# A chain of graph layers: the second pass over the edges made in source order, the edge weights looked up in the third

## The chip, the cores and the metric

The kernel runs on one core of a Trainium2 chip. What is measured is the time of one execution on the device, in microseconds.

## The reference

Four graph layers follow each other over the same graph of 3,125 nodes with 128 features each and 50,000 edges `src -> dst`. After each layer the result is added to `x` and normalised over the features. Cut to the parts that matter:

```python
# layer 0: two mean aggregations
h  = relu(mean_over_edges(x[src] -> dst) @ W1l.T + b1 + x @ W1r.T)
x  = layernorm(x + mean_over_edges(h[src] -> dst) @ W2l.T + b2 + h @ W2r.T)
# layer 1: two rounds of messages, both ways along every edge, a two-layer net per edge
x  = layernorm(x + message_net(x, edge_features))
# layer 2: one mean per destination and edge type (6 types)
mean[n, t] = segment_sum(x[src], dst * 6 + type) / max(count[n, t], 1)
x  = layernorm(x + relu(norm(einsum('ntd,tdo->no', mean, W_l) + x @ W_r.sum(0) + b.sum(0)) * gamma + beta))
# layer 3: a plain sum over the edges
x  = layernorm(x + relu((x + segment_sum(x[src], dst)) @ W.T + b))
```

The kernel turns the mean of layer 2 into a weighted sum: a table holds `y[n, t] = x[n] @ W_l[t]`, the row of each edge is gathered from it, and the edge's weight is `1 / max(count[dst, type], 1)`.

## The kernel before, in words

All of it is written engine by engine: each of the five engines has one instruction stream, and semaphores order them. Nodes are kept as 25 blocks of 128. A first stage sorts the edges into 432 chunks of 128, by block of the destination and inside that in runs of 4 edges by block of the source. There are three passes over all chunks of the kind `Linear` (a, b, c), two message passes each with a backward part, and one pass of the kind `Expanded` (d). The order is: sort, pass a (aggregates `x` and the counts), small products (aggT, h1, h1T, own_o0), pass b (aggregates `h1`), o0, normalisation, products, message 0, backward 0, message 1, backward 1, products y and r2, pass c (aggregates weighted rows of `y`), normalisations, pass d (the sum of layer 3), the last product and normalisation.

A **Linear** pass takes 27 iterations of 8 pairs of chunks, 216 pairs. GpSimd gathers one chunk's 128 rows from a table in HBM per instruction (L761), up to 8 pairs ahead. VectorE makes for each chunk a one-hot of the destinations (`hot`, L1312), TensorE multiplies one-hot and gathered rows into PSUM (L1861, "sums"; a pair's product stands in `sum_ps[n % 2]`, one bank with two chunks), and VectorE adds it to the accumulator of the chunk's block in SBUF (`add`, L1300). `sums(n)` waits for the adds of pair n - 2, as the bank is free only then. At the end of each iteration VectorE reads the block numbers of the next 16 chunks into registers.

Pass b also finds the edge weights: TensorE transposes the one-hot of pair n + 1 (`indicator`, L1835), ScalarE evacuates it (L976), TensorE multiplies it with the 6 inverse counts of the block (L1857, the look-up, into the bank of the pair's sums beside them), and VectorE takes out of it the count of the edge's own type (L1328 with `types1h`, then the reduction L1331 into `cw`, "edge_weight"). Pass c uses the weight as a second operand of the one-hot (L1312, `is_equal` then multiply), so no step of its own scales anything.

The **Expanded** pass d gathers nothing from HBM by edge. Its phase 1 takes 126 groups of 128 runs in source order: SyncE loads the group's source positions (L637), VectorE makes a one-hot of the sources, TensorE multiplies it with a block of nodes in SBUF (L2006, 4 matmuls of a 128x128 result a group), ScalarE evacuates 128x512, and GpSimd scatters it as runs of 4 rows to HBM (`source_rows`). Phase 2 starts when all of it is stored: SyncE loads slots of 8 chunks (L641), VectorE makes the destination one-hots, and TensorE sums them into `total_ps`, which stays in PSUM for all 25 blocks (L2022), so nothing is added chunk by chunk. It needs the source positions per group, `lane_dram`. They are made by 126 gathers on GpSimd out of `list_dram` (L822), which was stored right after pass a (L591), by four transposes (the stage "lanes", L1990) and a store (L633); all of that stands ahead of pass c.

SP's stream in order: list stores, the table of `h1`, the message tables and loads, the table of `y` (L631), `lane_dram` (L633), pass d. GpSimd's stream: pass a, pass b, messages and backward parts, the 126 list gathers, pass c, pass d's scatters.

Of the kernel before, what the change touches and what calls it, by code (L numbers as in the profile page):

```python
# [16 lines left out]
P = 128  # L17
# [83 lines left out]
def gnn_kernel(nc, src, dst, etype, x, ea, wpack, rows, out):  # L101
    ctx = ExitStack()
    with ctx:
# [9 lines left out]
        h1_dram = nc.dram_tensor("table_h1", (NPAD, D), F32).ap()  # L113
# [242 lines left out]
        class Stage:  # L356
# [10 lines left out]
            ("h1T", GROUPS, "act"), ("own_o0", GROUPS, "act"), ("agg2T", GROUPS, "act"),  # L367
# [6 lines left out]
            ("x2T", GROUPS, "act"), ("y", 2 * NB, "act"), ("r2", GROUPS, "act"),  # L374
            ("lanes", RUN, "act"), ("hT", GROUPS, "act"),
# [27 lines left out]
        class Linear:  # L403

            def __init__(self, name, number, rows_dram, index, counts=False, weighted=False, weights=False,
                         stored=0):
                self.gathered0 = number * PER_PASS
                self.rows, self.index, self.counts, self.weighted = rows_dram, index, counts, weighted
                self.weights = weights
                if weights:  # L410
                    self.turned, self.turned_out = sem(name + "_turned"), sem(name + "_turned_out")
                    self.c6 = sem(name + "_c6")
# [10 lines left out]
        Y0 = [16 * SORT_ITERS] * SORT_GROUPS + [32]  # L423
        Y1 = [Y0[h] + 16 * len(range(h, NB, 8)) for h in range(8)]

        class Expanded:

            def __init__(self, name, nodes, number):
                self.nodes = nodes
                self.lanes_in, self.lanes_in0 = y_out, Y1  # L430
                self.sent, self.sent0 = gathered_into, number * PER_PASS
                self.rows_in = y_out
                self.rows_in0 = [Y1[s] + 16 * BACK_ITERS for s in range(SLOTS)]
                self.src_hot = sem(name + "_src_onehot")
                self.rows_mm = sem(name + "_rows_mm")
                self.rows_out = sem(name + "_rows_out")
                self.onehot = sem(name + "_onehot")
                self.mm = sem(name + "_mm")
        stored_half = [sem(f"stored_half{h}") for h in range(2)]

        class Message:

            def __init__(self, m, stored):
                self.m, self.stored = m, stored
                self.idx_ready = sem(f"m{m}_index_ready")
                self.gathered, self.gathered0 = gathered_into, (2 + m) * PER_PASS
# [13 lines left out]
                self.b_in, self.b_in0 = group_in, m * 16 * BACK_ITERS  # L460
# [61 lines left out]
        for p in [pass_a, pass_b, pass_c]:  # L522
            counters += [p.added, p.mm]
        counters += [pass_d.src_hot, pass_d.rows_mm, pass_d.rows_out, pass_d.mm]
        counters += [pass_b.turned_out, pass_b.c6]
# [8 lines left out]
        def _(sp):  # L534
# [97 lines left out]
            sp.wait_ge(S["lanes"].out, S["lanes"].end)  # L632
            sp.dma_start(lane_dram.rearrange("(g e) l -> g e l", e=RUN), lane_rows[0:NG, :, :]).then_inc(meta_in, 16)  # L633
            sp.wait_ge(meta_in, LISTED + 16)

            def load_lanes(p, i, g):
                sp.dma_start(lane_in[:, g, :], lanes_of_group[bass.ds(i * BACK_GROUPS + g, 1), :].to_broadcast([P, RUN * P]))\  # L637
                    .then_inc(p.lanes_in[g], 16)

            def load_rows(p, s, chunk):  # L640
                sp.dma_start(rows_in[:, s * SLOT:(s + 1) * SLOT, :], xs_chunks[:, bass.ds(chunk, SLOT), :])\  # L641
                    .then_inc(p.rows_in[s], 16)

            def expanded(p):
                for g in range(BACK_GROUPS):
                    load_lanes(p, 0, g)
                with sp.Fori(0, BACK_ITERS - 1) as j:
                    for g in range(BACK_GROUPS):
                        sp.wait_ge(p.src_hot, START + j * BACK_GROUPS + (g + 1))
                        load_lanes(p, j + 1, g)  # L650
                sp.wait_ge(p.src_hot, START + NG)
                for g in range(BACK_GROUPS):
                    sp.wait_ge(p.sent[g], p.sent0 + 16 * BACK_ITERS)
                for s in range(SLOTS):
                    load_rows(p, s, s * SLOT)
                with sp.Fori(0, WIDE_ITERS - 1) as j:
                    for s in range(SLOTS):
                        sp.wait_ge(p.mm, START + j * WIDE_PAIRS + (SLOT // 2) * (s + 1))
                        load_rows(p, s, (j + 1) * WIDE + s * SLOT)

# [12 lines left out]
        def _(pool):  # L673
# [141 lines left out]
            linear(pass_a)  # L815
            linear(pass_b)
            for L in layers:
                message(L)
                runs_by_source(L)
            pool.wait_ge(meta_in, LISTED)  # L820
            for g in range(NG):
                pool.indirect_dma_start(  # L822
                    out=src_lanes[:, g * RUN:(g + 1) * RUN], out_offset=None, in_=list_dram,
                    in_offset=bass.IndirectOffsetOnAxis(ap=run_idx[:, g:g + 1], axis=0)).then_inc(lanes_in_order, 16)
            for h in range(8):
                pool.wait_ge(y_out[h], Y1[h])
            linear(pass_c)

            def expanded(p):
                for g in range(NG):  # L830
# [5 lines left out]
                        in_=src_rows_sb[:, n, :], in_offset=None).then_inc(p.sent[n], 16)  # L836

# [4 lines left out]
        def _(act):  # L842
# [127 lines left out]
            act.wait_ge(tables, STORED)  # L970
            evacuate("own_o0", nD)

            def indicator_out(p, n, count):
                act.wait_ge(p.turned, count + 1)
                act.wait_ge(p.mm, START + count - 3)
                act.activation(ot_sb[:, n % 4, :], tr_ps[n % 2][:, 0:2 * P], ACT.Copy).then_inc(p.turned_out, 1)  # L976

            indicator_out(pass_b, 0, 0)
            with act.Fori(0, ITERS) as i:
                for n in range(PAIRS):  # L980
                    indicator_out(pass_b, n + 1, i * PAIRS + (n + 1))
            evacuate("agg2T", nC)
# [53 lines left out]
            st = S["lanes"]  # L1036
            for e in range(RUN):
                act.wait_ge(st.mm, st.mm0 + e + 1)
                act.activation(lane_rows[0:NG, e, :], banks[e][0:NG, 0:P], ACT.Copy).then_inc(st.out, 1)
            norm(2)  # L1040
            norm(3)

            def expanded(p):
                with act.Fori(0, BACK_ITERS) as i:
                    for g in range(BACK_GROUPS):
                        act.wait_ge(p.rows_mm, START + i * BACK_GROUPS + (g + 1))
                        act.wait_ge(p.sent[g], i * 16 + p.sent0)
# [9 lines left out]
        def _(dve):  # L1057
# [249 lines left out]
            def linear(p):  # L1307
# [33 lines left out]
                if p is pass_b:  # L1341
                    dve.wait_ge(S["aggT"].out, S["aggT"].end)
# [743 lines left out]
```

## Time and profile before

| | us |
|---|---|
| median of three runs | 4915.79 |
| the three runs | 4912.67 to 4920.4 |
| the profiled execution | 4882.18 |
| its span | 4880.4 |
| pass b, from its first gather to the multiply by the inverse degrees | 1416.1 to 2006.8 |
| pass c, from its first gather to its last add | 3906.8 to 4462.1 |
| pass d, from its first load to its last add | 4508.2 to 4816.2 |

TensorE is busy 73% of the span, GpSimd 62%, VectorE 54%, ScalarE 24%. Each is an average over stages with different limits, so every stage is read from its own window of the timeline. "PEclk" is the clock granted to TensorE as a share of 2.4 GHz. In a row of the timeline the number in brackets is the idle time of that engine before it, with what ended it. In the trace the names of the buffers in SBUF are all "arena".

### The profile page before, as it was taken

How to read it: one execution, taken by the hardware profiler on the slowest of the kernel's cores; microseconds unless marked ns; L12 is line 12 of the kernel's file. 1: busy time of each engine (PE TensorE's matmuls, PEld its weight loads, DVE VectorE, ACT ScalarE, POOL GpSimd, SP SyncE). 2: the span in 40 equal slices, each digit the busy share in tenths (PEclk: the TensorE clock that was granted, in tenths of full speed). 3: DMA queues.
4: the chain of work that ended last, by engine and by line, in shares of the span. 5: the costliest groups of instructions: out<-in, count | busy, mean ns of one | idle time of the engine just before them, and what ended most of it. 6: DMA issues, size and time to landing. Idle time of an engine off the chain costs nothing.

```text
span 4880.4 us, 87232 instructions
## 1 busy us (share of the span) xinstructions
PE 3554.8 (73%) x19274; PEld 2837.3 (58%) x19275; DVE 2621.6 (54%) x8615; ACT 1167.5 (24%) x2765; POOL 3029.4 (62%) x3120
## 2 busy tenths in 40 slices
PE   6986665888889999677777686777668844442877
PEld 4765554777768888545554664555456533331775
DVE  6333335665515555577777447777744144445355
ACT  2321110000011111333333663333356300001411
POOL 0157777777717777277777546777657777773720
PEclk9999895555555555688888898888889655555997
DMA  9234333222311111467777656777765211113983
GB/s 296 64 105 133 130 124 80 52 53 53 50 28 50 52 53 52 53 171 187 189 186 169 169 132 179 188 190 189 174 164 140 83 53 52 52 53 36 400 277 98
DMA packets 599153, 605.04 MB, mean 124 GB/s; under 512 B 119729, under 2 KB 492954, under 8 KB 598953
## 3 DMA queue, kind: packets, MB, share of 16 engines
q0 software_dynamic: 138432, 353.24, 27.3%
q1 hardware_dynamic: 460650, 250.91, 19.4%
q8 instruction: 37, 0.61, 0.0%
q14 instruction: 34, 0.28, 0.0%
HBM read 401.59 MB, written 202.32 MB: 124 GB/s over the span
## 4 chain that ended last, share of the span: by engine, by line
PE 32%; issue 17%; POOL 17%; DVE 14%; DMA 12%; DVEq 5%; ACT 2%; POOLq 0%; ACTq 0%; SPq 0%
PE psum L1861 10%; POOL records L755 7%; POOL arena L761 5%; DMA arena<-table_y,gather_index_ring 4%; DVE arena L1300 3%; PE psum L1853 3%; DMA arena<-src_local_by_group 3%; POOL arena L822 2%; DVEq L1303 2%; PE psum L1857 2%; DVE arena L1396 2%; DVE arena L1383 2%; DMA arena<-backward_messages,run_of_lane 2%; PE psum L2022 2%; PE psum L1835 2%
## 5 line engine op out<-in xcount | busy, mean ns | idle before, releaser
L761 POOL DMA_INDIRECT arena<-table_uw,gather_index_ring x864 | 875.4, 1013 | 489.3 <-issue 237.5
L1861 PE MATMUL psum<-arena 128*128 128x128 f32 x2592 | 925.6, 478 | 292.9 <-DMA arena<-table_y,gather_index_ring 274.7
L1300 DVE TENSOR_TENSOR arena<-arena,psum 128x128 f32 (+1 forms) x2412 | 691.6, 287 | 779.2 <-PE psum L1861 487.0
L1861 PEld LDWEIGHTS psum<-arena 128*128 128x128 f32 x2592 | 671.0, 329 | 351.2 <-DVE arena L1300 271.2
L761 POOL DMA_INDIRECT arena<-table_h,gather_index_ring x432 | 408.4, 945 | 240.6 <-issue 112.5
L761 POOL DMA_INDIRECT arena<-x_in_rows,gather_index_ring x432 | 425.4, 985 | 139.2 <-issue 115.1
L755 POOL DMA_INDIRECT records<-arena,sort_index_ring x392 | 381.8, 974 | 199.6 <-issue 118.5
L761 POOL DMA_INDIRECT arena<-table_y,gather_index_ring x432 | 409.5, 948 | 131.7 <-issue 100.3
L1891 PE MATMUL psum<-arena 128*128 128x128 f32 x1728 | 332.1, 319 | 176.4 <-ACT arena L1009 159.0
L1881 PE MATMUL psum<-arena 128*128 x2592 | 455.1, 317 | 0.0
L1891 PEld LDWEIGHTS psum<-arena 128*128 128x128 f32 x1728 | 247.1, 206 | 270.7 <-DVE arena L1300 234.6
L1873 PE MATMUL psum<-ident,arena 128*128 128x128 f32 x868 | 214.9, 336 | 220.2 <-issue 117.2
L1001 ACT ACTIVATE arena<-psum 128x256 bf16<-128x256 f32 x434 | 166.3, 383 | 803.7 <-PE psum L1873 795.2
L1881 PEld LDWEIGHTS psum<-arena 128*128 128x128 bf16 x2592 | 285.0, 110 | 107.7 <-issue 0.2
L1916 PE MATMUL psum<-arena 128*128 128x128 f32 x2016 | 281.4, 290 | 76.1 <-ACT arena L870 49.0
L810 POOL DMA_INDIRECT arena<-backward_messages,run_of_lane x252 | 250.2, 993 | 137.4 <-issue 67.4
L1383 DVE TENSOR_TENSOR arena<-arena 128x512 f32<-128x512 f32 x432 | 297.5, 689 | 38.0 <-DMA arena<-table_uw,gather_index_ring 30.8
L1643 PE MATMUL psum<-arena 128*128 128x256 f32 x784 | 213.6, 419 | 136.0 <-DVE arena L1196 97.2
L1916 PEld LDWEIGHTS psum<-arena 128*128 128x128 f32 x2016 | 247.9, 195 | 109.6 <-ACT arena L870 77.9
L1396 DVE TENSOR_TENSOR arena<-arena,psum 128x512 f32<-128x512 f32 x432 | 294.3, 681 | 26.6 <-PE psum L1881 25.5
L1009 ACT ACTIVATE arena<-arena 128x512 f32<-128x512 f32 x432 | 269.4, 624 | 86.6 <-DVE arena L1396 86.5
L1873 PEld LDWEIGHTS psum<-ident,arena 128*128 128x128 f32 x868 | 111.8, 163 | 286.3 <-issue 161.1
(290 smaller groups left out, 5937.9 us busy)
## 6 DMA issues: line engine op xcount, KB each, us to landing
backward_messages<-arena SPq DMA_DIRECT2D x108, 516.0 KB
arena<-records SPq DMA_DIRECT2D x108, 512.0 KB
arena<-src_local_by_group SPq DMA_DIRECT2D x126, 256.0 KB, 8.4
source_rows<-arena SPq DMA_DIRECT2D x1, 27648.0 KB
arena<-source_rows SPq DMA_DIRECT2D x54, 512.0 KB, 4.6
arena<-table_uw,gather_index_ring POOLq DMA_INDIRECT x864
arena<-ea_in_rows SPq DMA_DIRECT2D x98, 128.0 KB, 2.2
table_y<-arena SPq DMA_DIRECT2D x25, 384.0 KB, 3.1
```

Of the source, the lines that this page charges most:

```text
L755: pool.indirect_dma_start(out=rec_dram, out_offset=bass.IndirectOffsetOnAxis(ap=srow[:, e:e + 1], axis=0), in_=staging[:, e, :], in_offset ...
L761: pool.indirect_dma_start(out=gat_sb[:, n, k, 0:wide], out_offset=None, in_=rows, in_offset=bass.IndirectOffsetOnAxis(ap=gring[:, 2 * n + ...
L810: pool.indirect_dma_start(out=hb_in[:, g % BACK_GROUPS, :], out_offset=None, in_=hb_runs, in_offset=bass.IndirectOffsetOnAxis(ap=run_idx[: ...
L1009: act.activation(hid[:, n, :, 0:2 * D], pre[:, n % 2, :, :], ACT.Relu).then_inc(L.relu, 1)
L1300: dve.tensor_tensor(slot, slot, ps, ALU.add).then_inc(p_added, 1)
L1383: dve.tensor_tensor(pre[:, n % 2, :, :].rearrange("p k (d f) -> p k d f", d=2), gat_sb[:, n, :, :].rearrange("p k (d f) -> p k d f", d=2), ...
L1396: dve.tensor_tensor(pre[:, n % 2, :, :], pre[:, n % 2, :, :], pre_ps[n % 4][:, :].rearrange("p (k f) -> p k f", k=2), ALU.add).then_inc(L. ...
L1861: last = pe.matmul(sum_ps[n % 2][:, k * 256:k * 256 + D], onehot[:, n % 4, k, :], gat_sb[:, n, k, 0:D], start=True, stop=True)
L1873: last = pe.transpose(tr_ps[n % 2][:, k * P:(k + 1) * P], onehot[:, n % 4, k, :], ident[:, :])
L1881: last = pe.matmul(pre_ps[n % 4][:, k * 2 * D:(k + 1) * 2 * D], ot_bf[:, n % 4, k * P:(k + 1) * P], piece[:, bass.ds(blks[2 * n + k], 1), ...
L1891: last = pe.matmul(sum_ps[n % 2][:, k * D:(k + 1) * D], onehot[:, n % 4, k, :], hid[:, n, k, 0:D], start=True, stop=True)
L1916: last = pe.matmul(banks[g][:, 0:D], back_hot[:, (2 * g + e // 2) % 7, e % 2, :], hb_rows[:, g, e, 0:D], start=e == 0, stop=e == RUN - 1)
```

## The change: what it does

Pass b becomes an `Expanded` pass like d, with the nodes of `h1` (`nD`) as its source. The table of `h1` in HBM and its store go away. The 126 list gathers, the stage "lanes" and the store of `lane_dram` are moved from ahead of pass c to right behind pass a, on GpSimd, TensorE, ScalarE and SyncE. VectorE adds `x` to own_o0 (now in `nC`) after the pass and multiplies the sums by the inverse degrees straight out of PSUM, seven instructions.

The weights are now found inside pass c. Its one-hots carry no weight. For pair n TensorE runs `indicator(n + 2)`, `look_up(n + 1)` and `sums(n)`, VectorE `add(n - 1)`, `weigh(n + 1)` and `hot(n + 3)`, and ScalarE `scale(n)`, which multiplies the gathered rows in place, and the evacuation of the indicator n + 2. `sums(n)` waits for `scaled(n)` instead of the gather; `look_up(n + 1)` waits for the adds of pair n - 1, because it writes into the bank of those sums. At an iteration's start stands `look_up(0)`, and VectorE's `weigh(0)` behind its block numbers. `types1h` is computed again by four VectorE instructions ahead of pass c.

```diff
-        h1_dram = nc.dram_tensor("table_h1", (NPAD, D), F32).ap()
...
         pass_a = Linear("a", 0, x, srcidx, counts=True)
-        pass_b = Linear("b", 1, h1_dram, srcidx, weights=True, stored=STORED)
-        layers = [Message(0, 3 * STORED), Message(1, 5 * STORED)]
-        pass_c = Linear("c", 4, y_dram, yidx, weighted=True, stored=5 * STORED)
-        pass_d = Expanded("d", nA, 5)
+        pass_b = Expanded("b", nD, 0, SORTED)
+        layers = [Message(0, 2 * STORED), Message(1, 4 * STORED)]
+        pass_c = Linear("c", 3, y_dram, yidx, weighted=True, stored=4 * STORED)
+        pass_d = Expanded("d", nA, 3, Y1)
...
-            for g0, g1 in TABLE_PARTS:
-                b = slice(4 * g0, min(4 * g1, NB))
-                sp.wait_ge(S["h1"].out, S["h1"].out0 + g1)
-                sp.dma_start(h1_dram.rearrange("(b p) f -> p b f", p=P)[:, b, :], nD[:, b, :]).then_inc(tables, 16)
...
+            expanded(pass_b)
...
+            linear(pass_a)
+            pool.wait_ge(meta_in, LISTED)
+            for g in range(NG):
+                pool.indirect_dma_start(
+                    out=src_lanes[:, g * RUN:(g + 1) * RUN], out_offset=None, in_=list_dram,
+                    in_offset=bass.IndirectOffsetOnAxis(ap=run_idx[:, g:g + 1], axis=0)).then_inc(lanes_in_order, 16)
+            expanded(pass_b)
+            for L in layers:
+                message(L)
+                runs_by_source(L)
+            for h in range(8):
+                pool.wait_ge(y_out[h], Y1[h])
+            linear(pass_c)
...
-            act.wait_ge(tables, STORED)
-            evacuate("own_o0", nD)
+            evacuate("own_o0", nC)
...
+            evacuate("agg2T", nB)
             norm(0)
...
+            def weighted(p):
+                def indicator_out(n, count):
+                    act.wait_ge(p.turned, count + 1)
+                    act.wait_ge(p.looked, START + count - 3)
+                    act.activation(ot_sb[:, n % 4, :], tr_ps[n % 2][:, 0:2 * P], ACT.Copy).then_inc(p.turned_out, 1)
+
+                def scale(i, n):
+                    act.wait_ge(p.c6, START + i * BODY + (2 * n + 2))
+                    act.wait_ge(p.gathered[n], i * 32 + (p.gathered0 + 32))
+                    for k in range(2):
+                        last = act.activation(gat_sb[:, n, k, 0:D], gat_sb[:, n, k, 0:D], ACT.Copy,
+                                              scale=cw[:, bass.ds(i * BODY + (2 * n + k), 1)])
+                    last.then_inc(p.scaled, 1)
+
+                indicator_out(0, 0)
+                indicator_out(1, 1)
+                with act.Fori(0, ITERS) as i:
+                    for n in range(PAIRS):
+                        scale(i, n)
+                        indicator_out(n + 2, i * PAIRS + (n + 2))
+
+            weighted(pass_c)
...
-                                                 cw[:, bass.ds(col, 1)] if p.weighted else None, ALU.is_equal,
-                                                 *([ALU.mult] if p.weighted else []))
+                                                 None, ALU.is_equal)
...
+                def weigh(i, n):
+                    dve.wait_ge(p.looked, START + i * PAIRS + (n + 1))
+                    dve.wait_ge(p.c6, START + i * BODY + 2 * n)
+                    dve.tensor_tensor(c6, sum_ps[n % 2].rearrange("p (k f) -> p k f", k=2)[:, :, D:ACCW],
+                                      types1h[:, bass.ds(i * BODY + 2 * n, 2), :], ALU.mult).then_inc(p.c6, 1)
+                    dve.wait_ge(p.c6, START + i * BODY + (2 * n + 1))
+                    dve.tensor_reduce(cw[:, bass.ds(i * BODY + 2 * n, 2)], c6, AX_X, ALU.add).then_inc(p.c6, 1)
+
                 def add(i, n, blks):
...
                             add(i, n - 1, blks)
+                        if p.weighted and n < PAIRS - 1:
+                            weigh(i, n + 1)
                         if n == 2 and p is pass_a:
                             take_fields(i + 1, i * 16 + 32)
...
+            expanded(pass_b)
+            dve.wait_ge(S["own_o0"].out, S["own_o0"].end)
+            link(dve.tensor_tensor(nC, nC, nA, ALU.add))
+            for g in range(GROUPS):
+                b = slice(blocks_of(g)[0], blocks_of(g)[-1] + 1)
+                dve.tensor_tensor(acc[:, b, 0:D],
+                                  total_ps[:, 512 * g:512 * g + width(g)].rearrange("p (b f) -> p b f", f=D),
+                                  invdeg[:, b].unsqueeze(2).to_broadcast([P, len(blocks_of(g)), D]), ALU.mult)\
+                    .then_inc(ready["agg2T"], 1)
+            norm(0, nA, sum_of("o0", nC), ready["x1T"])
...
+            every = slice(0, NCH)
+            row_f, src_f = hid_at[:, 0:NCH], hid_at[:, NCH:2 * NCH]
+            link(dve.tensor_copy(row_f, yidx[:, every]))
+            link(dve.tensor_copy(src_f, srcidx[:, every]))
+            link(dve.scalar_tensor_tensor(out=row_f, in0=src_f, scalar=-float(TYPES), in1=row_f,
+                                          op0=ALU.mult, op1=ALU.add))
+            link(dve.tensor_tensor(types1h[:, every, :], row_f.unsqueeze(2).to_broadcast([P, NCH, TYPES]),
+                                   iota_t[:, :].unsqueeze(1).to_broadcast([P, NCH, TYPES]), ALU.is_equal))
+            linear(pass_c)
...
+                    pe.wait_ge(p.turned_out, START + i * PAIRS + (n + 1))
+                    pe.wait_ge(p.added, START + i * BODY + 2 * (n - 1))
+                    for k in range(2):
+                        last = pe.matmul(sum_ps[n % 2][:, k * 256 + D:k * 256 + ACCW],
+                                         ot_sb[:, n % 4, k * P:(k + 1) * P],
+                                         icnt[:, bass.ds(blks[2 * n + k], 1), :].rearrange("p a t -> p (a t)"),
+                                         start=True, stop=True)
+                    last.then_inc(p.looked, 1)
+
+                indicator(0, 0)
+                indicator(1, 1)
                 with pe.Fori(0, ITERS) as i:
-                    blks = block_numbers(i) if p.weights else None
+                    blks = block_numbers(i)
+                    look_up(i, 0, blks)
                     for n in range(PAIRS):
-                        if p.weights:
...
-                        pe.wait_ge(p.onehot, i * PAIRS + (n + 1))
+                        indicator(n + 2, i * PAIRS + (n + 2))
+                        if n < PAIRS - 1:
+                            look_up(i, n + 1, blks)
+                        pe.wait_ge(p.scaled, i * PAIRS + (n + 1))
                         pe.wait_ge(p.added, START + i * BODY + 2 * (n - 1))
-                        pe.wait_ge(p.gathered[n], i * 32 + (p.gathered0 + 32))
...
-                                          ot_sb[:, n % 4, k * P:(k + 1) * P],
-                                          icnt[:, bass.ds(blks[2 * n + k], 1), :].rearrange("p a t -> p (a t)"),
-                                          start=True, stop=True)
                             last = pe.matmul(sum_ps[n % 2][:, k * 256:k * 256 + D], onehot[:, n % 4, k, :],
                                              gat_sb[:, n, k, 0:D], start=True, stop=True)
                         last.then_inc(p.mm, 1)
...
-            linear(pass_b)
-            turn("agg2T", acc, ready["agg2T"])
...
-            linear(pass_c)
...
+            expanded(pass_b)
+            turn("agg2T", acc, ready["agg2T"])
...
+            pe.wait_ge(S["r2"].out, S["r2"].end)
+            weighted(pass_c)
```

## Rows read from the trace of the kernel before

**Rows 1.** Windows; columns: stretch, us, busy PE, PEld, DVE, ACT, POOL, PEclk, DMA, GB/s.
```profile
1456.00:2007.00 551.00, 509.37 (x2162) 452.55 (x2162) 291.04 (x1356) 83.38 (x217) 393.35 (x416) 0.50 0.23 50
3906.00:4464.00 558.00, 259.49 (x868) 200.95 (x868) 243.38 (x920) 1.05 (x5) 410.02 (x433) 0.50 0.23 51
4508.00:4680.00 172.00, 133.73 (x1008) 127.94 (x1008) 64.67 (x128) 75.32 (x126) 122.98 (x125) 0.91 0.99 381
4690.00:4816.00 126.00, 111.56 (x864) 101.73 (x864) 100.51 (x431) 0.00 (x0) 0.00 (x0) 0.99 0.79 218
```

**Rows 2.** Instructions of L761, table y: ns min/median/max, first to last start.
```profile
L761 POOL DMA_INDIRECT arena<-table_y,gather_index_ring x432: 940/944/1030, 3906.8 to 4446.7; - x144
```

**Rows 3.** Timeline (start, us, engine, line, operation): the list and its gathers.
```profile
1359.77 0.29 SPq L591 DMA_DIRECT2D src_local_by_run<-arena  x1
...
3743.63 0.95 POOL L822 DMA_INDIRECT arena<-src_local_by_run,run_of_lane  x1 [0.30 <-issue]
...
3908.76 1.13 PE L1990 MATMUL psum<-ident,arena 128*126 128x128 f32 x4 [21.29 <-DMA arena<-src_local_by_run,run_of_lane]
...
3910.23 0.36 SPq L633 DMA_DIRECT2D src_local_by_group<-arena  x1
```

**Rows 4.** Page, part 6 (last number: us from issue to landing).
```profile
table_y<-arena SPq DMA_DIRECT2D x25, 384.0 KB, 3.1
```

**Rows 5.** Timeline: ends of the second pass's two neighbours, and the last pass.
```profile
1452.63 3.49 DVE L1347 TENSOR_TENSOR arena<-arena 128x3200 f32<-128x3200 f32 x1 [83.12 <-ACT arena L849]
...
2006.78 3.90 DVE L1520 TENSOR_TENSOR arena<-arena,inv_degree 128x512 f32<-128x512 f32 x7
...
4508.16 51.28 SPq L637 DMA_DIRECT2D arena<-src_local_by_group  x47
...
4685.32 26.34 SPq L641 DMA_DIRECT2D arena<-source_rows  x15
...
4812.27 3.88 DVE L1594 TENSOR_TENSOR arena<-psum,arena 128x512 f32<-128x512 f32 x7 [1.53 <-PE psum L2022]
```

**Rows 6.** Timeline: ahead of the third pass, and its last pair.
```profile
3822.45 31.35 SPq L631 DMA_DIRECT2D table_y<-arena  x25
...
3887.51 0.28 ACT L849 ACTIVATE arena<-psum 128x128 f32<-128x128 f32 x1 [0.85 <-PE psum L1817]
...
4461.40 0.71 DVE L1300 TENSOR_TENSOR arena<-arena,psum 128x128 f32 x2 [1.83 <-PE psum L1861]
```

**Rows 7.** Timeline: one pair of the third pass.
```profile
4103.58 1.19 PE L1861 MATMUL psum<-arena 128*128 128x128 f32 x4 [1.25 <-DMA arena<-table_y,gather_index_ring]
...
4105.02 0.73 DVE L1300 TENSOR_TENSOR arena<-arena,psum 128x128 f32 x2 [1.20 <-PE psum L1861]
```

**Rows 8.** Timeline: a pair of the second pass with its look-up.
```profile
1970.07 0.59 PE L1857 MATMUL psum<-inv_type_count,arena 128*128 x2 [0.98 <-DVE arena L1300]
...
1970.51 0.77 PE L1861 MATMUL psum<-arena 128*128 128x128 f32 x2
...
1971.08 0.43 PE L1857 MATMUL psum<-inv_type_count,arena 128*128 x2
...
1971.36 0.78 PE L1861 MATMUL psum<-arena 128*128 128x128 f32 x2
...
1972.39 0.17 DVE L1328 TENSOR_TENSOR arena<-psum,arena 128x12 f32<-128x12 f32 x1 [1.93 <-PE psum L1861]
...
1972.68 0.17 DVE L1331 TENSOR_REDUCE edge_weight<-arena 128x12 f32 x1
```

**Rows 9.** Timeline: the second pass where an iteration ends, and a scaling.
```profile
1714.74 0.72 DVE L1300 TENSOR_TENSOR arena<-arena,psum 128x128 f32 x2
...
1717.02 0.48 DVE L1312 TENSOR_SCALAR arena<-iota,dst_local 128x128 f32<-128x128 f32 x2 [1.48 <-issue]
...
1717.56 0.69 PE L1835 MATMUL psum<-ident,arena 128*128 128x128 f32 x2 [1.02 <-DVE arena L1312]
...
3718.84 0.69 ACT L862 ACTIVATE arena<-iota,arena 128x128 f32<-128x128 f32 x2
```

More of the change, by code:

```diff
@@ L373, in gnn_kernel @@
             ("ah1", GROUPS, "act"), ("o1", GROUPS, "dve"),
[L374 to L375 removed]
+            ("x2T", GROUPS, "act"), ("y", 2 * NB, "act"), ("r2", GROUPS, "act"), ("hT", GROUPS, "act"),
             ("o3", GROUPS, "act")]}
@@ L631, in _ @@
                 sp.dma_start(y_v[:, b, :], y_ring[:, b % 8, :]).then_inc(y_out[b % 8], 16)
[L632 to L659, printed above, removed]
             sp.wait_ge(ready["hT"], GROUPS)
@@ L1035, in _ @@
             evacuate("r2", nC)
[L1036 to L1039, printed above, removed]
+            def weighted(p):
[17 more added lines that the diff above has]
+            weighted(pass_c)
             norm(2)
             norm(3)
[L1043 to L1047, printed above, removed]
-                        act.activation(src_rows_sb[:, g, :], banks[g], ACT.Copy).then_inc(p.rows_out, 1)
             expanded(pass_d)
@@ L1340, in linear @@
                     list_half(gring, p.index, h, h * HALF, p.idx_ready)
-                if p is pass_b:
-                    dve.wait_ge(S["aggT"].out, S["aggT"].end)
                 clear(p)
-                if p is pass_b:
-                    dve.wait_ge(S["own_o0"].out, S["own_o0"].end)
-                    link(dve.tensor_tensor(nD, nD, nA, ALU.add))
-                hot(0, 0)
-                ahead = 2 if p.weights else 1
-                if p.weights:
-                    hot(0, 1)
+                ahead = 3 if p.weighted else 1
+                for n in range(ahead):
+                    hot(0, n)
                 with dve.Fori(0, ITERS) as i:
                     blks = block_numbers(i)
+                    if p.weighted:
+                        weigh(i, 0)
                     for n in range(PAIRS):
@@ L1936, in _, with emit_lanes, expanded @@
             node_rows("own_o0", [(nB, W("w2r"))], R("b2"))
-            linear(pass_b)
+            def emit_lanes(e, bank):
+                return pe.transpose(bank[0:NG, 0:P], src_lanes.rearrange("p (g e) -> p e g", e=RUN)[:, e, :],
+                                    ident[:, :])
+            pe.wait_ge(lanes_in_order, 16 * NG)
+            groups("lanes", emit_lanes)
+            pe.wait_ge(S["lanes"].out, S["lanes"].end)
+            def expanded(p):
+                with pe.Fori(0, BACK_ITERS) as i:
+                    blks = nc.values_load_multi_w_load_instructions(
+                        group_row[0:1, bass.ds(BACK_LAG + i * BACK_GROUPS, BACK_GROUPS)], engines=PE_ENGINE,
+                        min_val=0, max_val=NB - 1, skip_runtime_bounds_check_because="a group's block")[1]
+                    for g in range(BACK_GROUPS):
+                        pe.wait_ge(p.src_hot, START + i * BACK_GROUPS + (g + 1))
+                        pe.wait_ge(p.rows_out, START + i * BACK_GROUPS + (g - 6))
+                        for e in range(RUN):
+                            last = pe.matmul(banks[g][:, e * D:(e + 1) * D], src_hot[:, g, e * P:(e + 1) * P],
+                                             p.nodes[:, bass.ds(blks[g], 1), :].rearrange("p a f -> p (a f)"),
+                                             start=True, stop=True)
+                        last.then_inc(p.rows_mm, 1)
+                pe.wait_ge(acc_clear, clears[p])
+                with pe.Fori(0, WIDE_ITERS) as i:
+                    for s in range(SLOTS):
+                        blks = nc.values_load_multi_w_load_instructions(
+                            blkrow[0:1, bass.ds(i * WIDE + s * SLOT, SLOT)], engines=PE_ENGINE, min_val=0, max_val=NB - 1,
+                            skip_runtime_bounds_check_because="a chunk's block is a count of at most NB - 1 blocks")[1]
+                        pe.wait_ge(p.rows_in[s], i * 16 + (p.rows_in0[s] + 16))
+                        for c in range(0, SLOT, 2):
+                            n = (SLOT * s + c) // 2
+                            pe.wait_ge(p.onehot, i * WIDE_PAIRS + (n + 1))
+                            for k in range(2):
+                                at = total_ps.rearrange("p (b f) -> p b f", b=NB)[:, bass.ds(blks[c + k], 1), :]
+                                last = pe.matmul(at.rearrange("p a f -> p (a f)"), onehot[:, n % 4, k, :],
+                                                 rows_in[:, s * SLOT + c + k, :], start=False, stop=False,
+                                                 skip_group_check=True)
+                            last.then_inc(p.mm, 1)
```

201 lines of the change are left out of this document (88 added, 113 removed).

## The prediction

> **What bounds the kernel now.** I read the windows by stage first, because the page's shares are averages over stages with different limits. In pass b and in pass c TensorE is granted 0.50, its 1.2 GHz level, and in the two phases of pass d 0.91 and 0.99, nearly its 2.4 GHz level [rows 1]. Pass b has TensorE busy 509 of 551 us, pass c only 259 of 558. What sets the pace of c is read from its gathers: 432 of them, 0.94 us each, with 0.30 us of issue between [rows 2, 3]. That is 1.25 us a chunk, 2.50 a pair, 540 us in all, against 555 us from its first gather to its last add (4461.40 + 0.71) [rows 2, 6]. TensorE's sums are the waiting side ("1.25 <-DMA arena<-table_y") [rows 7]. So c is bound by GpSimd's issue with TensorE half idle, and b is GpSimd and a nearly full slow TensorE together. Pass d is bound otherwise: in phase 1 the DMA engines are busy 0.99 of the time, in phase 2 TensorE 112 of 126 us [rows 1]. The change puts d's form in b's place and loads b's look-up onto c. Two sums follow, one for each.
>
> **Stage b, the new pass.** Pass d as it is now: from its first load at 4508.16 to the first of the adds behind it at 4812.27 is 304.1 us, of which phase 1 takes 177.2 (to 4685.32) [rows 5]. I take it over unchanged: the work is the same, only the nodes differ.
>
> What stands ahead of it is moved work. The list is stored at 1359.77 + 0.29, and a store of this kind lands in 3.1 us [rows 3, 4], so GpSimd, done with pass a by then, starts its 126 gathers near 1363. At the old place the first starts at 3743.63 and the transposes behind the last start at 3908.76, 165.1 us [rows 3]; so here they start at 1528.1, the store of the lanes is issued 1.5 us later (3910.23 against 3908.76) and lands 3.1 later, at 1532.7. The products aggT to own_o0 hide the gathers only until about 1452.6, where VectorE's add for own_o0 begins [rows 5]; the other 75 us lie bare, with TensorE idle. At the old place r2 ended at 3887.8 and the transposes at 3908.8, so just 21 us of the same gathers were bare, behind backward 1 and y [rows 3, 6].
>
> Then 1532.7 + 304.1 = 1836.8, and the add of x to own_o0 (3.49 us for 3,200 elements [rows 5]), which now stands behind the pass: 1840.3 where the multiplies start. Before, they started at 2006.78 [rows 5]: −166.5. The seven multiplies read PSUM, as the seven adds after pass d do in about the same time (3.88 against 3.90 [rows 5]): 0. The transposes behind them start at the full clock instead of half: −1.5, an estimate. The table of h1 was stored beside other products: 0. Stage b: **−168**. Bounds: if the gathers share DMA with nothing and start at once, −3; if phase 1 is slowed or the lanes land later, +10.
>
> **Stage c, the start.** TensorE no longer waits for the lanes, so it starts at 3887.8 [rows 6] instead of 3910. The table of y is issued by 3853.8 and lands by 3857 [rows 4, 6], and GpSimd, its list gathers gone, begins there: 30 us ahead, with 8 pairs of room, so the first rows are in. Recomputing the types is 3 x 432 + 2,592 elements on VectorE, at the 1.09 ns of 3.49 us for 3,200 [rows 5] 4.3 us; it lies under the products y and r2, which don't use VectorE, and costs 4.3 if that cover were gone. From TensorE's start to the first sums: transposes 0.69 [rows 9], evacuation about 0.4 (128x128 took 0.28 [rows 6], this is twice as wide) and its hand-overs, look-up 0.72, VectorE's two steps and the scaling (below): 3.5 us. First sums at 3891.3.
>
> **Stage c, the loop.** The look-up writes into the bank of the sums, so there is a ring that was not there: sums(n − 1), adds(n − 1), look_up(n + 1), sums(n). From the start of a pair's sums to the start of its adds: 4103.58 to 4105.02, 1.44 us. The two adds: 0.73 [rows 7], 0.72 as a rule [rows 9]. From VectorE's end to TensorE's start: 1717.02 + 0.48 to 1717.56, 0.06 [rows 9]. The two look-ups: the first 0.44 until what is next starts (1970.07 to 1970.51), the second 0.28 (1971.08 to 1971.36) [rows 8]: 0.72. Sum **2.94 us a pair**, against 2.50 for the gathers. So GpSimd, the bound so far, falls behind the ring and waits.
>
> Two more branches must fit in 2.94. VectorE: after its adds it waits for the look-up (0.06 + 0.72 and about 0.25 of hand-over), weighs (1972.39 to 1972.68, 0.29, and 0.17 [rows 8]), makes two one-hots (0.48 [rows 9]): 1.97 from the adds' end, when the next adds are due 2.94 − 0.72 = 2.22 after it. It fits, by 0.25. Weight: look-up's end, 0.25, 0.46, then two activations of 128x128, 0.69 by the like ones [rows 9], and two hand-overs: 1.6 us, which lies beside sums(n) and indicator(n + 3) and is due 2.94 after sums(n) started. It fits. ScalarE does 0.69 + 0.4 a pair.
>
> At an iteration's end sums(7) needs no look-up before it and comes 1.19 + 0.69 = 1.88 after sums(6) [rows 7, 9]. But sums(0) of the next must wait for adds(7) (1.44), VectorE's block numbers (1714.74 to 1717.02, 2.28 from the adds' start [rows 9]), weigh 0.46, scale 0.69, hand-overs 0.1: 4.97. Together 6.85 where two regular pairs are 5.88: +0.97 an iteration. 8 x 2.94 + 0.97 = 24.5; x 27 = 661.5, less 2.8 in the last, which ends with its adds. End 3891.3 + 661.5 − 2.8 = 4550.0 against 4462.1: **+88**.
>
> Bounds a pair: below, a look-up of two at 0.285 each (0.57): 2.79, −32 us; above, the hand-over from sums to VectorE as long as in pass b (1970.51 to 1972.39, less the 0.28 of the look-up between: 1.60 [rows 8]): 3.10, +35; with VectorE's branch over by as much again, 3.25, +67.
>
> **Sum.** −168 + 88 = −80 from here on, as all behind it only shifts. Against the profiled 4882.2 that is 4802; the median of the runs is 4915.8, 0.7% above the profiled execution, so I subtract from the median: **4836 us**, −1.6%.
>
> **Rivals.**
>
> *The clock of c is released.* In c TensorE's work nearly doubles: transposes, look-ups and sums are 0.69 + 0.72 + 1.19 = 2.6 of 2.94 us. If it were granted its 2.4 GHz level, the ring would fall to about 1.44 − 0.6 + 0.72 + 0.06 + 0.36 = 2.0, under the gathers' 2.50, and c would end near 3857 + 540 + 27 x 0.6 = 4413, 49 earlier than before: total −217, 4699. Against it: pass b did the same work with TensorE busy 92% and stayed at 0.50 [rows 1]. 6%. The Trainium skill (TensorE: Matmul & The Clock Gate, Part 1) says that the throttled state is the default and that activity releases it, which would make this the outcome; by that rule the time would be 4699, and the row of pass b does not bear it out.
>
> *The ring is longer than it looks (slower).* The gain of b is spent when c takes 80 us more than forecast, that is 0.37 us a pair: 3.31 instead of 2.94. VectorE's branch has only 0.25 to spare, and after each overrun adds(n) is late, then the look-up. Were all in series (1.44 + 0.72 + 0.06 + 0.72 + 0.25 + 0.46 + 0.69 + 0.1 = 4.44), c would take 324 more: 5160. For it: each term crosses engines and the slack is thin. Against it: sums(n) and the weighing of n + 1 have no tie. 8%, with half of it between 4916 and 5000.
>
> *The new pass b runs at half clock (slower).* It stands behind a stretch in which TensorE idles 75 us. At 0.50 one of its matmuls takes 0.30 (1.19 for four [rows 7]), eight a group 2.4 us against 1.37 now: +125 in phase 1, and in phase 2 four a pair, 216 x 1.19 = 257 against 122: +100 or more. Net about +145, 5061. Against it: pass d follows normalisations with TensorE idle too, and was granted 0.91 [rows 1]. 4%.
>
> *The ring does not bind,* as the look-up's wait is met beside the transposes and c keeps the gathers' pace: total −210, within the first rival's time. 3%.
>
> **How the numbers follow.** Forecast case, 79%: 2.79 to 3.25 a pair, 4794 to 4903. Rivals 6, 8, 4, 3%. The range for 8 in 10 runs from 4775 to 4895. About 0.2%, 10 us, is what a measurement of this kernel tells from no change. Faster 0.88, within it 0.03, slower 0.09.
>
> **What would show it.** No table of h1; pass b in two windows of about 177 and 127 us at a clock over 0.9, ahead of it some 75 us with an idle TensorE. In c a granted 0.50, look-ups whose wait ends with VectorE's L1300 adds, sums that wait for nothing long, GpSimd's gathers waiting for TensorE in every pair, 24.5 us an iteration, the last add near 4382 on the scale of the new trace. Wrong if the sums wait for ScalarE's scaling, if adds wait on VectorE's own one-hots, or if the clock differs in b or c.

## The result, and the profile after

The changed kernel takes 4864.15 us (median of six runs, 4861.8 to 4884.65), the kernel before beside it 4915.16 us (median of six, 4893.29 to 4927.56). The ratio is 0.9912, 95% interval 0.9888 to 0.9935: 51 us less between the medians, 43 us by the ratio. The forecast was 80 us less, 4836 us, range 4775 to 4895. The direction and the mechanism hold; pass c took 28 us longer than forecast.

The profiled execution took 4862.66 us (span 4860.8), only 20 us less than the one of the kernel before (4882.18), which lies 33 us under the median of its kernel's six runs. What is behind that is told with the first experiment.

By stages, in windows of the changed kernel (columns as in [rows 1]):

```profile
1534.00:1710.00 176.00, 131.14 (x1008) 126.41 (x1008) 67.84 (x135) 75.30 (x126) 127.43 (x126) 0.89 0.97 372
1712.00:1838.00 126.00, 111.83 (x864) 101.98 (x864) 97.05 (x425) 0.00 (x0) 0.00 (x0) 0.97 0.81 225
3748.00:4440.00 692.00, 576.61 (x2164) 452.09 (x2164) 296.54 (x1352) 227.79 (x650) 393.32 (x416) 0.50 0.20 39
```

The new pass b is pass d over again: nearly the full clock, DMA at 0.97 in phase 1. Pass c stays at 0.50, and its TensorE is now busy 577 us where it was 259.

Stage b in the timeline:

```profile
1365.78 1.19 POOL L824 DMA_INDIRECT arena<-src_local_by_run,run_of_lane  x1 [21.48 <-DMA src_local_by_run<-arena]
...
1528.33 1.13 PE L1975 MATMUL psum<-ident,arena 128*126 128x128 f32 x4 [72.59 <-DMA arena<-src_local_by_run,run_of_lane]
...
1532.28 38.03 SPq L597 DMA_DIRECT2D arena<-src_local_by_group  x37
...
1712.38 45.77 SPq L601 DMA_DIRECT2D arena<-source_rows  x24
...
1837.69 3.49 DVE L1556 TENSOR_TENSOR arena<-arena 128x3200 f32<-128x3200 f32 x1 [1.53 <-PE psum L2005]
1841.22 3.88 DVE L1559 TENSOR_TENSOR arena<-psum,inv_degree 128x512 f32<-128x512 f32 x7
```

TensorE waits 72.59 us for the list gathers, bare as forecast. The multiplies start at 1841.2 where they started at 2006.8 [rows 5]: 165.6 us earlier.

Pass c: the end of r2, the first look-up, and the last adds.

```profile
3747.72 0.28 ACT L846 ACTIVATE arena<-psum 128x128 f32<-128x128 f32 x1 [0.85 <-PE psum L1840]
...
3749.84 1.01 PE L1881 MATMUL psum<-inv_type_count,arena 128*128 x4 [0.68 <-ACT arena L1040]
...
4438.33 0.29 DVE L1310 TENSOR_TENSOR arena<-arena,psum 128x128 f32 x1
```

From the end of r2 (3748.0) to the last add (4438.6) 690.6 us pass, where 574.3 did (3887.8 to 4462.1, [rows 6]): +116.3 instead of the forecast +88. An iteration takes 25.49 us, as its first look-up and the next iteration's show:

```profile
4055.66 1.01 PE L1881 MATMUL psum<-inv_type_count,arena 128*128 x4 [0.76 <-DVE arena L1310]
...
4081.15 1.01 PE L1881 MATMUL psum<-inv_type_count,arena 128*128 x4 [0.72 <-DVE arena L1310]
```

One pair of it on TensorE (L1874 transposes, L1881 look-ups, L1899 sums), then on VectorE (L1310 adds, L1336 and L1339 weighing, L1322 one-hots):

```profile
4064.29 1.02 PE L1881 MATMUL psum<-inv_type_count,arena 128*128 x4
4065.16 1.20 PE L1899 MATMUL psum<-arena 128*128 128x128 f32 x4
4066.53 0.69 PE L1874 MATMUL psum<-ident,arena 128*128 128x128 f32 x2 [0.17 <-DVE arena L1322]
4067.37 1.02 PE L1881 MATMUL psum<-inv_type_count,arena 128*128 x4
4068.24 1.20 PE L1899 MATMUL psum<-arena 128*128 128x128 f32 x4
```

```profile
4063.43 0.72 DVE L1310 TENSOR_TENSOR arena<-arena,psum 128x128 f32 x2
4065.57 0.17 DVE L1336 TENSOR_TENSOR arena<-psum,arena 128x12 f32<-128x12 f32 x1 [1.42 <-PE psum L1881]
4065.86 0.17 DVE L1339 TENSOR_REDUCE edge_weight<-arena 128x12 f32 x1
4066.00 0.48 DVE L1322 TENSOR_SCALAR arena<-iota,dst_local 128x128 f32<-128x128 f32 x2
4066.51 0.72 DVE L1310 TENSOR_TENSOR arena<-arena,psum 128x128 f32 x2
```

A pair takes 3.08 us (4065.16 to 4068.24), not 2.94. The ring as forecast is there: sums at 4065.16, their adds at 4066.51 (1.35), adds done at 4067.23 (0.72), look-up at 4067.37 (0.14), next sums at 4068.24 (0.87). And VectorE has no idle time ahead of its adds: 0.72 adds, 1.42 waiting for the look-up, 0.43 to the one-hots, 0.51 to the adds is 3.08 again. These are two loops of the same length, so the trace alone can't say which one binds. In each iteration GpSimd stands still once, until sums free its rows (the page gives 188.9 us of its wait to them):

```profile
4066.50 0.94 POOL L758 DMA_INDIRECT arena<-table_y,gather_index_ring  x1 [0.30 <-issue]
4073.28 0.94 POOL L758 DMA_INDIRECT arena<-table_y,gather_index_ring  x1 [5.84 <-PE psum L1899]
```

### The profile page after: what moved, and what is told of

Read it like the earlier page. It is cut to its first block, busy times and chain, and to the rows that moved or that the text cites. A ratio compares the mean times of both kernels' runs of the same rounds, so it can differ in the third digit from the quotient of the medians.

```text
span 4860.8 us, 90365 instructions
## 1 busy us (share of the span) xinstructions
PE 3621.3 (75%) x20284; PEld 2876.1 (59%) x20285; DVE 2552.3 (53%) x8257; ACT 1385.7 (29%) x3324; POOL 2742.3 (56%) x2814
## 4 chain that ended last, share of the span: by engine, by line
PE 30%; issue 19%; POOL 18%; DVE 14%; DMA 11%; DVEq 5%; ACT 3%; POOLq 0%; ACTq 0%; SPq 0%
POOL records L752 7%; POOL arena L758 5%; PE psum L1865 4%; PE psum L2005 4%; DMA arena<-table_uw,gather_index_ring 4%; PE psum L1881 3%; DVE arena L1310 3%; PE psum L1862 3%; POOL arena L824 2%; DMA arena<-backward_messages,run_of_lane 2%; DMA source_rows<-arena,run_written_by_lane 2%; DVEq L1313 2%; POOL source_rows L817 2%; PE psum L1874 2%; POOL arena L807 1%
## 5 line engine op out<-in xcount | busy, mean ns | idle before, releaser
L758 POOL DMA_INDIRECT arena<-table_uw,gather_index_ring x864 | 873.1, 1011 | 630.7 <-DVE gather_index_ring L1305 330.3
L1310 DVE TENSOR_TENSOR arena<-arena,psum 128x128 f32 (+1 forms) x1980 | 568.5, 287 | 474.5 <-PE psum L1865 163.6
L758 POOL DMA_INDIRECT arena<-table_y,gather_index_ring x432 | 408.4, 945 | 410.9 <-PE psum L1899 188.9
L1928 PE MATMUL psum<-arena 128*128 128x128 f32 x1728 | 339.7, 324 | 192.4 <-ACT arena L1008 183.9
L1918 PE MATMUL psum<-arena 128*128 x2592 | 460.8, 320 | 0.0
L1928 PEld LDWEIGHTS psum<-arena 128*128 128x128 f32 x1728 | 252.1, 210 | 286.7 <-DVE arena L1310 244.7
L1989 PE MATMUL psum<-arena 128*128 x2016 | 264.1, 295 | 117.0 <-DVE arena L1541 83.2
L817 POOL DMA_INDIRECT source_rows<-arena,run_written_by_lane x252 | 255.0, 1012 | 165.4 <-ACT arena L978 99.6
L1953 PE MATMUL psum<-arena 128*128 128x128 f32 x2016 | 280.7, 291 | 76.4 <-ACT arena L867 54.0
L1865 PE MATMUL psum<-arena 128*128 128x128 f32 x864 | 333.5, 490 | 0.0
L1989 PEld LDWEIGHTS psum<-arena 128*128 128x128 f32 x2016 | 253.9, 209 | 127.5 <-issue 127.2
L1541 DVE TENSOR_SCALAR arena<-arena,lane_number 128x512 f32<-128x512 f32 x252 | 127.8, 507 | 361.5 <-DMA arena<-src_local_by_group 310.6
L1953 PEld LDWEIGHTS psum<-arena 128*128 128x128 f32 x2016 | 249.5, 196 | 107.6 <-ACT arena L867 79.8
```

What stands on the lines that cost most here:

```text
L758: pool.indirect_dma_start(out=gat_sb[:, n, k, 0:wide], out_offset=None, in_=rows, in_offset=bass.IndirectOffsetOnAxis(ap=gring[:, 2 * n + ...
L817: pool.indirect_dma_start(out=xs_dram, out_offset=bass.IndirectOffsetOnAxis(ap=run_to[:, g:g + 1], axis=0), in_=src_rows_sb[:, n, :], in_o ...
L1310: dve.tensor_tensor(slot, slot, ps, ALU.add).then_inc(p_added, 1)
L1865: last = pe.matmul(sum_ps[n % 2][:, k * 256:k * 256 + D], onehot[:, n % 4, k, :], gat_sb[:, n, k, 0:D], start=True, stop=True)
L1918: last = pe.matmul(pre_ps[n % 4][:, k * 2 * D:(k + 1) * 2 * D], ot_bf[:, n % 4, k * P:(k + 1) * P], piece[:, bass.ds(blks[2 * n + k], 1), ...
L1928: last = pe.matmul(sum_ps[n % 2][:, k * D:(k + 1) * D], onehot[:, n % 4, k, :], hid[:, n, k, 0:D], start=True, stop=True)
```

## The experiments

Each ratio is to the kernel before on the same chip, with its 95% interval in brackets; the median of the kernel before there was 4885.6 us for the first four experiments and 4869.1 us for the others, so times in us are compared within each of these groups only, and ratios across them.

**The message passes, twice.** Between stage b and pass c, 26 us were lost: 165.6 us ahead at the multiplies, 139.8 at the end of r2. 25 of them went in the two message passes, whose code did not change: 618.7 and 621.6 us from first to last gather, where the kernel before has 610.5 and 604.8. The first and the last gather of the two together (backward 0 lies between them), in the kernel before and in the changed one:

```profile
L761 POOL DMA_INDIRECT arena<-table_uw,gather_index_ring x864: 940/946/1487, 2075.4 to 3548.8; - x173
```

```profile
L758 POOL DMA_INDIRECT arena<-table_uw,gather_index_ring x864: 940/946/1493, 1909.2 to 3409.0; - x173
```

> The kernel before, unchanged, profiled once more. In its first profile the two message passes took 610.5 and 604.8 us from first to last gather, in the changed kernel's 618.7 and 621.6. If this is something that the change does (another layout of the tables in HBM), this profile shows about 605 to 611 again. If it is how executions differ, one or both passes take 615 to 625 here and the span lies nearer to 4900 than to 4880.

The profile of the kernel before, taken once more (4890.89 us), shows 607.7 and 612.3 us.

> The changed kernel with the table of h1 declared and stored as before, though nobody reads it, so that the later tables lie where they lay. Theory of the layout: the message passes come back to 605 to 611 us, 4864 - 25 = 4839. Rival, executions differ: the message passes stay within 612 to 625 and the time within 8 us of the changed kernel's 4864; the store itself is hidden under products.

The edit: `table_h1` is declared again ahead of the other tables, and SP stores it as before.

```diff
+            for g0, g1 in TABLE_PARTS:
+                b = slice(4 * g0, min(4 * g1, NB))
+                sp.wait_ge(S["h1"].out, S["h1"].out0 + g1)
+                sp.dma_start(h1_dram.rearrange("(b p) f -> p b f", p=P)[:, b, :], nD[:, b, :]).then_inc(tables, 16)
```

Message passes of 607.8 and 613.4 us, median 4839.52 us, ratio 0.9911 [0.9884, 0.9938] where the change has 0.9912. The passes did come back to about 610, and the time is the 4839 of the layout theory, but both came so without the table too: 610.8 and 609.2 us and 4839.35 us in the next run. Over the seven kernels after the changed one the fourteen passes took 606.7 to 615.4, mean 610.4, against 608.8 for the four of before. So the layout does nothing.

The rival, that executions differ, is not the whole of it either, for it was not that one execution. All six runs of the changed kernel (4861.8 to 4884.65) lie above all eight of table_kept and hot_first (4829.0 to 4850.19), and the medians differ by 25 us, as much as the message passes do; of the six runs of the kernel before beside them five (4912.67 to 4927.56) lie above all seven beside these experiments (4861.25 to 4894.15). What was measured in the first comparison was 25 to 30 us longer, with either kernel, while the first profile of the kernel before, at 4882.18, was not. That the message passes were what was longer in all these runs is likely and not shown, since only one execution there was profiled; why they were is open. The comparison by ratio, 0.9912 there and 0.9911 here, is untouched by it. Without the 25 us the stages give −165.6 + 116.3 = −49, the medians −51.

**VectorE's order alone.**

> In pass c VectorE makes the one-hots of pair n + 3 before it weighs pair n + 1, so they lie under the wait for the look-up. Theory A, both loops are equally long (the ring of the bank 1.37 + 0.72 + 0.14 + 0.87 = 3.10, VectorE's own order 0.72 + 1.42 + 0.46 + 0.48 = 3.08): VectorE's order falls to 2.6, the ring holds, 3.05 to 3.10 us a pair, time within 8 us of 4864. Theory B, VectorE's order alone made 3.08 of the forecast 2.94: 2.94 a pair, 30 us less, 4834.

Added behind `add(i, n - 1, blks)`; the old places of `weigh` and `hot` go for pass c:

```diff
+                        if p.weighted:
+                            hot(i, n + ahead)
+                            if n < PAIRS - 1:
+                                weigh(i, n + 1)
```

Ratio 0.9905 [0.9880, 0.9930], and the adds of c run from 3725.26 to 4409.9, 684.6 us, in the changed kernel from 3753.90 to 4438.6, 684.7. VectorE now waits ahead of its adds, and the look-up still ends its wait with them:

```profile
4057.98 1.01 PE L1884 MATMUL psum<-inv_type_count,arena 128*128 x4 [0.58 <-DVE arena L1310]
4058.85 1.20 PE L1902 MATMUL psum<-arena 128*128 128x128 f32 x4
4059.84 0.64 PE L1877 MATMUL psum<-ident,arena 128*128 128x128 f32 x2
4061.05 1.01 PE L1884 MATMUL psum<-inv_type_count,arena 128*128 x4 [0.58 <-DVE arena L1310]
4061.92 0.56 PE L1902 MATMUL psum<-arena 128*128 128x128 f32 x1
```

```profile
4060.20 0.71 DVE L1310 TENSOR_TENSOR arena<-arena,psum 128x128 f32 x2 [0.46 <-PE psum L1902]
```

3.07 us a pair. Theory A is borne out: the ring holds by itself.

**The bank alone.**

> In pass c the look-up writes into banks 2 and 3, which are free, and waits for the weighing of pair n - 1 instead of the adds of pair n - 1. Theory, the shared bank makes the ring: inside an iteration the pairs go at TensorE's own 2.4 or the gathers' 2.5 us, the iteration's end keeps its 5.2 us, so 7 x 2.4 + 5.2 = 22 us an iteration instead of 25.5, 27 times: 95 us less, about 4769. Rival 1, TensorE's work at half clock is the bound (0.69 + 1.02 + 1.20 = 2.91 a pair in busy time): 24.5 an iteration, 27 us less, 4837. Rival 2, the gathers are the bound already: no gain, 4864.

```diff
-                    pe.wait_ge(p.added, START + i * BODY + 2 * (n - 1))
+                    pe.wait_ge(p.c6, START + i * BODY + (2 * n - 3))
                     for k in range(2):
-                        last = pe.matmul(sum_ps[n % 2][:, k * 256 + D:k * 256 + ACCW],
+                        last = pe.matmul(pre_ps[n % 2][:, k * 256 + D:k * 256 + ACCW],
```

(`weigh` reads `pre_ps` likewise. The bank and the wait change together, as the wait is there only for the bank.) Ratio 0.9736 [0.9710, 0.9761], 4760.11 us: 1.76% of 4885.6, 86 us below the change. The first rival (4837) and the second (4864) are far off; the theory had 4769. From the first adds to the last it is 606.2 us (3731.83 to 4338.1), where the changed kernel has 684.7. A pair falls to 2.57, not to the 2.4 or 2.5 expected, and an iteration from 25.5 to 22.5 (look-ups at 4019.97 and 4042.53). What holds it at 2.57 is the transposes' wait for one-hots:

```profile
4029.50 0.69 PE L1874 MATMUL psum<-ident,arena 128*128 128x128 f32 x2 [0.17 <-DVE arena L1322]
4029.98 0.86 PE L1881 MATMUL psum<-inv_type_count,arena 128*128 x4
4030.70 1.20 PE L1899 MATMUL psum<-arena 128*128 128x128 f32 x4
4032.07 0.69 PE L1874 MATMUL psum<-ident,arena 128*128 128x128 f32 x2 [0.17 <-DVE arena L1322]
```

So the order that gave nothing before should give something now.

**Both.**

> Own banks for the look-up, and the one-hots made before the weighing. With own banks alone a pair took 2.57 us: transposes, look-up, weighing, one-hots and back to the transposes. If that loop is the cause, the one-hots ahead of the weighing open it: TensorE's own order 1.02 + 0.48 + 0.72 + the rest gives 2.3 to 2.4, the gathers 2.50; with the iteration's end 7 x 2.36 + 5.1 = 21.6 us an iteration instead of 22.5, 25 us less, ratio to before 0.968 where own banks had 0.974. Rival, the gathers are the bound at 2.5: 5 us at most, 0.973.

The edit is the two above together.

Ratio 0.9637 [0.9606, 0.9668], 4700.57 us; the forecast 0.968 was too cautious. A pair takes 2.13 us, with no idle time on TensorE:

```profile
4018.11 0.86 PE L1884 MATMUL psum<-inv_type_count,arena 128*128 x4
4018.82 1.20 PE L1902 MATMUL psum<-arena 128*128 128x128 f32 x4
4019.81 0.64 PE L1877 MATMUL psum<-ident,arena 128*128 128x128 f32 x2
4020.24 0.86 PE L1884 MATMUL psum<-inv_type_count,arena 128*128 x4
4020.95 1.20 PE L1902 MATMUL psum<-arena 128*128 128x128 f32 x4
```

That is faster than the gathers' 2.50, so their pace is the bound again: an iteration takes 20.0 us (sums of pair 0 at 4052.62 and 4072.63), which is 16 gathers. From first to last gather it is 567.0 us, in the changed kernel 706.6, in own_bank 630.7. The 27 us above 540 are one wait near the start, for the first sums:

```profile
3743.31 0.95 POOL L758 DMA_INDIRECT arena<-table_y,gather_index_ring  x1 [25.68 <-PE psum L1902]
```

> As bank_hot, and VectorE weighs the first pair of an iteration before it reads the block numbers, not after. The block numbers end about 0.7 us after the look-up is there, so the iteration's end gets 0.7 us shorter, 27 times: 19 us less than bank_hot, ratio about 0.964. Rival, TensorE's own block numbers ahead of the look-up set the iteration's end: no more than 5 us less.

The line that moves, beside the edits of bank_hot:

```diff
+                    if p.weighted:
+                        weigh(i, 0)
                     blks = block_numbers(i)
-                    if p.weighted:
-                        weigh(i, 0)
```

Ratio 0.9621 [0.9588, 0.9654], 4691.64 us: 9 us less between the medians, inside the noise of the ratios, and the gathers take 565.0 instead of 567.0. The reason given for the 19 us was wrong: the sums that wait at an iteration's end are caught up with before the gathers are, so shortening them buys next to nothing. Of the kernels that leave nothing out this is the fastest, 3.8% below before.

**The first half alone.**

> Only the first half of the change: pass b in the new form; pass c as before, with a constant in the place of the weights, which are nowhere looked up (left out). Pass c then keeps the gathers' pace: 555 us from its first gather, which starts when the table of y has landed, so it ends 165 us earlier than in the changed kernel; ratio 0.991 - 0.034 = 0.957. The forecast's own terms would give 168 + 50 = 218 us below before, 0.956. If instead pass b's gain were smaller than its window says, 0.965 or more.

The one-hots of c carry the constant as the second operand, as those of the kernel before carry the weight.

Ratio 0.9610 [0.9578, 0.9642], 4685.66 us: both forecast figures (0.957 and 0.956) lie just outside the interval, and so does the rival's 0.965. From the end of r2 (3717.0) to the last add (4257.9) pass c takes 540.9 us: against 690.6 in the change, the weights cost 149.7 us there, not 165. The missing 15 us: the gathers do start when the table has landed (3685.64), but after 16 of them, 8 pairs, they wait 18.3 us for the first sums, which stand behind r2. Against bank_hot_early's gathers (565.0) these take 558.2: with the bank and the order mended, finding the weights in c costs less than 10 us.

**The bare list gathers.**

> The changed kernel with only the first 7 of the 126 list gathers (the other source positions are left out). If these gathers alone hold back the new pass b, the transposes behind them start right after the products at about 1456 instead of 1528 and everything after shifts by 72 us: ratio 0.991 - 0.015 = 0.976. If something else would hold it back then, less.

Ratio 0.9735 [0.9692, 0.9779], 86 us below the change by the ratios, give or take 24. In the trace the transposes start at 1430.44 instead of 1528.33, 98 us earlier, not 72. The other 26 are the products', which ended near 1430 instead of 1456 at another granted clock. The list is not the reason, for in hot_first, which has all 126 gathers, the products end near 1430 too. Here is the same stretch in the changed kernel and in short_list:

```profile
1365.00:1385.00 20.00, 19.16 (x75) 15.34 (x73) 4.01 (x7) 4.37 (x9) 14.65 (x16) 0.59 0.07 2
1385.00:1405.00 20.00, 20.00 (x66) 15.25 (x65) 0.00 (x0) 1.20 (x2) 15.12 (x17) 0.50 0.07 2
```

```profile
1365.00:1385.00 20.00, 19.05 (x110) 14.70 (x109) 1.52 (x3) 3.24 (x7) 5.49 (x6) 1.00 0.04 2
1385.00:1405.00 20.00, 18.44 (x100) 14.17 (x99) 0.00 (x0) 5.29 (x11) 0.00 (x0) 0.90 0.00 1
```

## Why the prediction was right, point by point

- **Stage b, forecast −166.5 up to the multiplies, measured −165.6.** Each term held: gathers from 1365.8 (1363), the transposes 1528.3 (1528.1), the first load 1532.3 (1532.7), the pass to its add 305.4 (304.1). The gathers started 2.8 us late, and from their first to the transposes 162.5 us passed, not 165.1.
- **Half clock in the new pass b (4%)** did not happen: 0.89 and 0.97, in bank_hot 0.86 and 0.96.
- **The start of c** held: TensorE went on to it right behind r2, the types were under y, and the first look-up came 1.8 us after r2's end; the first sums at 3752.5 were 4.5 after it (3.5).
- **The ring, forecast 2.94, measured 3.08: this is the term that failed**: 0.14 x 216 = 30 us, less 3 that the iterations' ends took less, are the 28 that c was short. Both its hand-over and its look-up were mis-sized. The look-up was read from [rows 8] as 0.44 + 0.28, where the look-ups stood between sums; two in a row ahead of the sums take 0.87. VectorE to TensorE takes 0.14, not 0.06; the sums to the adds 1.35, not 1.44: together +0.14. The bound 3.10 held it, but not for its reason: it stood on sums to adds taking 1.60, and that hop came out shorter than forecast, not longer.
- **VectorE's branch, "it fits, by 0.25",** missed too: its wait for the look-up is 1.42, not 1.03, and from the adds' end to the next adds it is 2.36 (4064.15 to 4066.51), not 1.97, so it is as long as the ring. By the prediction's own signs, adds right behind VectorE's one-hots would have been one of being wrong; they do stand there without a gap. hot_first shows that this alone cost nothing, own_bank and bank_hot that it is the next bound (2.57 to 2.13).
- **The gathers' wait** was forecast in every pair; it comes once an iteration, 5.8 us long. The pace is the ring's all the same.
- **The iteration's end:** 25.5 us an iteration is 8 x 3.08 + 0.85; forecast +0.97.
- **The clock of c (6%)** stayed at 0.50 with TensorE busy 577 of 692 us, and was 0.53 in bank_hot, with 348 of 400 us busy; there, from 4053 to 4067, TensorE is busy all 14.00 us at a granted 0.50. The Trainium skill (TensorE: Matmul & The Clock Gate, Part 1) says that activity releases the throttle. By that rule the pass would have gone up to the 2.4 GHz level; the measured 0.50 to 0.53 is against it here, and no run shows why.
- **"The ring does not bind" (3%)** is refuted by own_bank, and "slower" was not near: the ring would have to reach 3.31.
- **The last add** came at 4438.6, not near 4382: 28 of the 57 us are c, 26 the stages between the multiplies and r2, the rest stage b.
- **The sum** was right in sign and too large by 29 us against the medians (37 by the ratio), and 28 of it is c. The profiled executions differ by 20 us in span because of 25 us in their message passes, and 4 more in pass d and behind it.

## What to carry to other kernels

When a product is put into a bank that another product uses, draw the ring that its new wait closes, and size every hop by a row where the same operations stand in the same order: the hops here summed to 2.94 on paper and 3.08 on the chip, and 30 us hung on it. Then look for the loop of nearly the same length behind it: the order of one engine cost nothing while the bank held, and 1.0% of the time, some 48 us, once it was free (ratio 0.9736 to 0.9637). And before comparing two profiles stage by stage, see how each lies to the median of the runs beside it, and take one of them again: stages that nobody touched differed by 25 us between the two, and the profile of the kernel before lay 33 us under its median.

## What the runs showed of the hardware

The same products behind pass a (about 1365 to 1455) ran at a granted 0.58 or 0.59 and then 0.50, the 1.2 GHz level, in five of the ten profiled executions (before twice, after, table_kept, own_bank), and at 1.00 and then 0.90 to 0.93, near the 2.4 GHz level, in the other five; TensorE was then done with them near 1430 instead of 1456. Four of the fast five differ from the changed kernel only in pass c, so the code of this stage is hardly the reason; each changed kernel was profiled once, though. In the new order the list gathers cover the products, so it makes no difference when they end, while in the kernel before pass b starts behind them. The seven runs of before beside the last four kernels fell into two groups, 4865.9 to 4869.1 and 4886.9 to 4888.3, with a mean granted clock of 0.735 to 0.739 and of 0.732 to 0.734; that this is the clock of these products is not shown.
